# A graph layer's two hops: the edges of 14 of 25 destination spans packed into ten gathered tiles per block

## What was changed

The first 14 spans' edges of a block, which are distinct rows anywhere in those spans, are now put into ten tiles of 128, with no regard to span. All ten are fetched by indirect DMA. The other 11 spans (14 to 24) are cells fetched by products. So a block has 11 product cells and 10 fetched tiles, where it had 14 and 11.
To pack, a count of each cell's edges is taken ahead of the ranking (36 comparisons of 14 spans' keys on VectorE and 72 products), running sums of the counts are given to the ranking as a start, and ranks are taken modulo 128. After the tables are made, `pack` on VectorE picks, for each partition, the first, second, ... tenth filled place among its 14. If a block holds more than 1280 such edges, or a cell more than 128, the kernel takes its other, slow path, as it did before for a cell of more than 128. The order in a block is now product cell, fetched tile, ten times, and a last product cell. Some semaphores are shared with an earlier stage.

```diff
-BY_DMA = [J for J in range(1, NJ, 2) if J != 11]
-BY_PE = [J for J in range(NJ) if J not in BY_DMA]
-NP, NQ = len(BY_PE), len(BY_DMA)
-GROUP_AT = (0, 4, 8, 11, 14)
+
+PACKED, NQ = 14, 10
+BY_PE = list(range(PACKED, NJ))
+NP = len(BY_PE)
+COUNTED = ((0, 9), (9, PACKED))
+PK = 8192
+GROUP_AT = (0, 3, 6, 9, 11)
 GROUPS = len(GROUP_AT) - 1
-GROUP = 4
+GROUP = 3
...
         fetched = [words(work, D) for _ in range(RING)]
-        row_no = words(work, NQ * NT).rearrange("p (m b) -> p m b", b=NT)
+        row_no, fetch_src, fetch_w = [words(work, NQ * NT) for _ in range(3)]
...
+            def compare_keys(t, spans):
+
+                at_ = [P, spans, KEYS // 2, 2]
+                keys = iota[:, 0:KEYS].rearrange("p (a u) -> p a u", u=2).unsqueeze(1).to_broadcast(at_)
+                dve.tensor_tensor(hot_keys[t % HOTS][:, 0:spans * KEYS].rearrange("p (j a u) -> p j a u", j=spans, u=2), keys,
+                                  key_of[:, t, 0:spans].unsqueeze(2).to_broadcast(at_), ALU.is_equal).then_inc(hot_made, 1)
+
             def make_hot(t):
 
-                at_ = [P, NJ, KEYS // 2, 2]
-                keys = iota[:, 0:KEYS].rearrange("p (a u) -> p a u", u=2).unsqueeze(1).to_broadcast(at_)
                 if t >= HOTS:
                     dve.wait_ge(rank_mm, len(RANKED) * (t - HOTS + 2))
-                dve.tensor_tensor(hot_keys[t % HOTS].rearrange("p (j a u) -> p j a u", j=NJ, u=2), keys,
-                                  key_of[:, t].unsqueeze(2).to_broadcast(at_), ALU.is_equal).then_inc(hot_made, 1)
+                compare_keys(t, NJ)
...
+            for t in range(BT):
+                if t >= HOTS:
+                    dve.wait_ge(counted, t - HOTS + 1)
+                compare_keys(t, PACKED)
+            chain(dve.memset(base_f, 0.0))
+            chain(dve.memset(base_h, 0.0))
+            dve.wait_ge(counted, BT)
+            for r, (a, b) in enumerate(COUNTED):
+                counts = bank(5 + r, (b - a) * KEYS).rearrange("p (j a) -> p j a", a=KEYS)[:, :, 0:NT]
+                for J in range(a, b):
+                    chain(dve.tensor_tensor(base_f[:, J + 1, 0:NT], base_f[:, J, 0:NT], counts[:, J - a, :], ALU.add))
+                chain(dve.scalar_tensor_tensor(out=temp[0][:, 0:(b - a) * NT].rearrange("p (j a) -> p j a", a=NT), in0=counts,
+                                               scalar=P + 0.5, in1=ones[:, 0:1].unsqueeze(2).to_broadcast([P, b - a, NT]),
+                                               op0=ALU.is_gt, op1=ALU.mult, accum_out=tally[:, 2 + r:3 + r]))
+            chain(dve.scalar_tensor_tensor(out=temp[0][:, 0:NT], in0=base_f[:, PACKED, 0:NT], scalar=NQ * P + 0.5,
+                                           in1=ones[:, 0:1].to_broadcast([P, NT]), op0=ALU.is_gt, op1=ALU.mult,
+                                           accum_out=tally[:, 4:5]))
+            chain(dve.tensor_copy(base_i, base_f[:, 0:PACKED, :].rearrange("p j a -> p (j a)")))
+            chain(dve.tensor_scalar(base_i, base_i, P - 1, None, ALU.bitwise_and))
+            dve.tensor_copy(base_h[:, 0:PACKED * KEYS], base_i).then_inc(based, 1)
...
+            upto_ = slice(0, PACKED * BT)
+            chain(dve.tensor_scalar(temp[1][:, upto_], temp[0][:, upto_], P - 0.5, -float(P), ALU.is_gt, ALU.mult))
+            chain(dve.tensor_tensor(temp[0][:, upto_], temp[0][:, upto_], temp[1][:, upto_], ALU.add))
...
-            def number_rows():
-
-                for m, J in enumerate(BY_DMA):
-                    last = dve.tensor_scalar(row_no[:, m, :], dst_tab[:, J * NT:(J + 1) * NT], float(J * SPAN - 1), None, ALU.add)
-                last.then_inc(numbered, 1)
+            def pack():
+
+                dst_, src_, w_ = [of[:, 0:NK] for of in (dst_tab, src_tab, w_tab)]
+
+                def span(of, J):
+
+                    return of[:, J * NT:(J + 1) * NT]
+
+                def spans(of):
+
+                    return of.rearrange("p (j b) -> p j b", b=NT)
+
+                chain(dve.tensor_scalar(filled, dst_, 0.0, None, ALU.is_gt))
+                chain(dve.tensor_copy(span(upto, 0), span(filled, 0)))
+                for J in range(1, PACKED):
+                    chain(dve.tensor_tensor(span(upto, J), span(upto, J - 1), span(filled, J), ALU.add))
+                chain(dve.tensor_tensor(nth, upto, filled, ALU.mult))
+                chain(dve.scalar_tensor_tensor(out=packed, in0=src_, scalar=float(PK), in1=dst_, op0=ALU.mult, op1=ALU.add))
+                chain(dve.tensor_scalar(packed, packed, -1.0, None, ALU.add))
+                chain(dve.scalar_tensor_tensor(out=spans(packed), in0=span_no[:, 0:PACKED].unsqueeze(2).to_broadcast([P, PACKED, NT]),
+                                               scalar=float(SPAN), in1=spans(packed), op0=ALU.mult, op1=ALU.add))
+                for m in range(NQ):
+                    from_ = slice(m * NT, NK)
+                    for of, to, some in ((packed, packed_f, chosen[0]), (w_, fetch_w, chosen[1])):
+                        chain(dve.scalar_tensor_tensor(out=some[:, from_], in0=nth[:, from_], scalar=float(m + 1), in1=of[:, from_],
+                                                       op0=ALU.is_equal, op1=ALU.mult))
+                        chain(dve.tensor_reduce(span(to, m), some[:, from_].rearrange("p (j b) -> p b j", b=NT), AX_X, ALU.add))
+                chain(dve.tensor_copy(packed_i[0], packed_f[:, 0:NQ * NT]))
+                chain(dve.tensor_scalar(packed_i[1], packed_i[0], 13, P + P - 1, ALU.logical_shift_right, ALU.bitwise_and))
+                chain(dve.tensor_scalar(packed_i[2], packed_i[0], PK - 1, None, ALU.bitwise_and))
+                chain(dve.tensor_copy(fetch_src, packed_i[1]))
+                dve.tensor_copy(row_no, packed_i[2]).then_inc(numbered, 1)
...
-                dve.tensor_scalar(put_w[fetch_slot(q, m)], iota[:, 0:P], column(src_tab, BY_DMA[m], k, q),
-                                  column(w_tab, BY_DMA[m], k, q), ALU.is_equal, ALU.mult).then_inc(put_w_made, 1)
+                dve.tensor_scalar(put_w[fetch_slot(q, m)], iota[:, 0:P], column(fetch_src, m, k, q),
+                                  column(fetch_w, m, k, q), ALU.is_equal, ALU.mult).then_inc(put_w_made, 1)
...
-                for J in range(NJ):
-                    if J in BY_PE:
-                        p = BY_PE.index(J)
-                        if p in GROUP_AT:
-                            g = GROUP_AT.index(p)
-                            if g + 1 < GROUPS:
-                                pick_both(h, k, q, g + 1)
-                            else:
-                                pick_both(h, *next_block(k, q), 0)
-                        put_src(h, k, q, p + 1)
-                        lo(h, k, q, p)
-                    else:
-                        put_weight(h, k, q, BY_DMA.index(J) + 1)
-                    if J == 7 and is_block(*last_block(k, q)):
+                for p in range(NP):
+                    if p in GROUP_AT:
+                        g = GROUP_AT.index(p)
+                        if g + 1 < GROUPS:
+                            pick_both(h, k, q, g + 1)
+                        else:
+                            pick_both(h, *next_block(k, q), 0)
+                    put_src(h, k, q, p + 1)
+                    lo(h, k, q, p)
+                    if p < NQ:
+                        put_weight(h, k, q, p + 1)
...
-            number_rows()
             dve.wait_ge(w_added, NJ)
-            dve.wait_ge(consts_made, 13)
+            pack()
...
+                    mm = pe.matmul(bank(5 + r, (b - a) * KEYS), ones_h, hot_keys[t % HOTS][:, a * KEYS:b * KEYS],
+                                   start=(t == 0), stop=(t == BT - 1))
+                mm.then_inc(counted, 1)
+            pe.wait_ge(based, 1)
...
+                        pe.matmul(to, ident_h, base_h[:, cols], start=True, stop=True, skip_group_check=True)
+                    pe.matmul(to, before_big, hot_keys[t % HOTS][:, cols], start=False, stop=True,
...
             def hop_block(h, k, q):
-                for J in range(NJ):
-                    if J in BY_PE:
-                        p = BY_PE.index(J)
-                        gather(h, k, q, p + AHEAD)
-                        add_up(h, k, q, p)
-                    else:
-                        add_fetched(h, k, q, BY_DMA.index(J))
+                for p in range(NP):
+                    gather(h, k, q, p + AHEAD)
+                    add_up(h, k, q, p)
+                    if p < NQ:
+                        add_fetched(h, k, q, p)
 
```

More of the change, by code:

```diff
@@ L252, in gnn @@
         dst_turned = [w1_hi_all[:, 400 + k * P:400 + (k + 1) * P] for k in range(2)]
-        not_before, before_big, minus_big = [w1_hi_h[:, 1400 + k * P:1400 + (k + 1) * P] for k in range(3)]
+        not_before, before_big, minus_big, ones_h, ident_h = [w1_hi_h[:, 1400 + k * P:1400 + (k + 1) * P] for k in range(5)]
+        base_h = sum_h[:, 4000:4000 + NJ * KEYS]
+        base_f = sum_b[:, 2800:2800 + (PACKED + 1) * KEYS].rearrange("p (j a) -> p j a", a=KEYS)
```

(94 more changed lines are left out.)

## What the kernel has to compute

```python
h = relu(layernorm(x))
support = h @ weight
h1 = segment_sum(w[:, None] * support[dst], src, N)      # hop 1
h2 = segment_sum(w[:, None] * h1[dst], src, N)           # hop 2
x = x + relu(hw[0] * h1 + hw[1] * h2 + h)
# then a second graph layer: segment_sum(g[src], dst), four products with batch norm and ELU
```

## Where the time went without the edit

| what | value |
|---|---|
| time, median of 3 runs | 3856.2 us (3852.78 to 3865.36) |
| the profiled execution's own time | 3849.02 us |
| span of the profile | 3847.5 us |
| TensorE busy over the span | 3299.3 us (86%) |
| VectorE busy over the span | 3084.9 us (80%) |
| GpSimd busy over the span | 1261.5 us (33%) |
| 1000 to 1200 us, hop 1: TensorE, VectorE, GpSimd busy | 176.69, 171.81, 131.97 us of 200 |
| 1800 to 2000 us, hop 2: TensorE, VectorE, GpSimd busy | 176.79, 187.29, 123.70 us of 200 |
| granted TensorE clock there, share of full speed | 0.98 and 0.97 |

### Its profile

The page is one execution under the profiler, slowest core; times in us unless marked ns, Lnnn a source line. Parts: engine busy times, 40 slices in busy tenths (PEclk is TensorE's granted clock), DMA queues, the critical chain, the costliest instruction groups (busy, mean ns, idle before and its releaser), DMA issues.

```text
span 3847.5 us, 87984 instructions
## 1 busy us (share of the span) xinstructions
PE 3299.3 (86%) x21251; PEld 2918.7 (76%) x21251; DVE 3084.9 (80%) x9086; ACT 1706.5 (44%) x3731; POOL 1261.5 (33%) x1197
## 2 busy tenths in 40 slices
PE   4565688888888878888888879999999869989989
PEld 3334478888788867877877869999999748878877
DVE  5899988888888899999999987777777555548766
ACT  3100033333333344444444456666666435547656
POOL 1113366666667656666666620000000010001000
PEclk9788899999999989999999989999999979999999
DMA  4100055555455545555555510000000002233213
GB/s 122 34 1 2 2 145 145 140 143 145 132 145 146 136 129 152 146 146 146 144 145 151 145 48 2 1 1 1 1 1 1 23 7 93 92 124 103 95 59 123
DMA packets 191903, 338.08 MB, mean 88 GB/s; under 512 B 32932, under 2 KB 130108, under 8 KB 191612
## 3 DMA queue, kind: packets, MB, share of 16 engines
q1 hardware_dynamic: 139868, 193.92, 16.9%
q0 software_dynamic: 51744, 141.36, 13.9%
HBM read 283.55 MB, written 51.62 MB: 87 GB/s over the span
## 4 chain that ended last, share of the span: by engine, by line
PE 59%; DVE 21%; issue 8%; DMA 7%; ACT 2%; DVEq 2%; POOL 1%; POOLq 0%; SPq 0%; ACTq 0%
PE ps L1973 15%; PE ps L1895 9%; PE ps L1916 7%; DMA work<-far_table,work 6%; PE ps L1946 5%; PE ps L1948 5%; PE ps L1947 5%; PE ps L1961 4%; DVE sum_b_h L1311 3%; PE ps L1908 3%; DVE work_r L1414 2%; PE ps L1909 2%; PE ps L2087 2%; DVE work L1406 1%; DVE sum_b L1275 1%
## 5 line engine op out<-in xcount | busy, mean ns | idle before, releaser
L807 POOL DMA_INDIRECT work<-far_table,work x1078 | 1121.7, 1041 | 636.6 <-PE ps L1916 384.5
L934 ACT ACTIVATE work_r<-ps,edge_buf 128x256 fp32r<-128x256 f32 x1372 | 650.0, 474 | 1030.4 <-PE ps L1895 1004.7
L1895 PE MATMUL ps<-big_r,work_r 128*128 128x256 f32 x5292 | 1063.1, 323 | 26.0 <-DVE work_r L1384 25.3
L1895 PEld LDWEIGHTS ps<-big_r,work_r 128*128 128x128 f32 x5292 | 809.6, 192 | 98.2 <-issue 28.5
L1916 PE MATMUL ps<-work 128*128 128x256 f32 x2156 | 670.4, 393 | 92.1 <-DMA work<-far_table,work 76.6
L1973 PE MATMUL ps<-work_r,big_r 128*128 128x256 f32 x4900 | 739.7, 303 | 0.0
L1973 PEld LDWEIGHTS ps<-work_r,big_r 128*128 128x128 f32 x4900 | 677.1, 194 | 0.2 <-ACT work_r L1016 0.2
L1414 DVE SCALAR_TENSOR_TENSOR work_r<-ps,edge_buf,work_r 128x256 fp32r<-128x256 f32 x1372 | 654.1, 477 | 10.3 <-ACT work_r L934 3.6
L1016 ACT CAST work_r<-ps 128x256 fp32r<-128x256 f32 x1225 | 456.1, 372 | 296.7 <-PE ps L1961 295.2
L1908 PE MATMUL ps<-work_r 128*128 128x256 f32 x1372 | 406.0, 296 | 112.4 <-DVE work_r L1414 112.2
L1569 DVE TENSOR_SCALAR work_h<-iota,edge_buf 128x128 bf16<-128x128 bf16 x1225 | 311.1, 254 | 185.1 <-PE ps L1961 132.3
(11 more groups left out here) (186 smaller groups left out, 4119.6 us busy)
## 6 DMA issues: line engine op xcount, KB each, us to landing
work<-dst_rows SPq DMA_DIRECT2D x196, 256.0 KB
work<-dst_rows SPq DMA_DIRECT2D x196, 192.0 KB
z_dram<-sum_b SPq DMA_DIRECT2D x24, 964.0 KB, 4.1
sum_b<-z_dram SPq DMA_DIRECT2D x24, 964.0 KB, 5.4
work<-far_table,work POOLq DMA_INDIRECT x1078
far_table<-sum_b SPq DMA_DIRECT2D x50, 128.0 KB, 2.6
w<-x SPq DMA_DIRECT2D x49, 128.0 KB, 2.3
x_dram<-w_hi SPq DMA_DIRECT2D x49, 128.0 KB
```

Of the source, the lines that this page charges most:

```text
L807: pool.indirect_dma_start(fetched[s], None, far_table[h], bass.IndirectOffsetOnAxis(row_i[q % 2][:, m:m + 1], 0)).then_inc(rows_in[s], 16)
L934: act.activation(msgs[s][:, 0:D], bank(s, D), ACT.Copy, scale=column(w_tab, BY_PE[p], k, q)).then_inc(hi_made, 1)
L1895: mm = pe.matmul(bank(s, D), pick[g % 2][b][:, j * P:(j + 1) * P], halves_r[:, 2 * J + b, x, :], start=(b, x) == of[0], stop=(b, x) == of[-1])
```

## Forecast, written ahead of the run

No single engine was taken as the hops' limit; the ring of four buffers gave less than the engines' work allowed, so 15.6 us per block. 3856 - 206 (hops) + 60 (preparation) = 3710 us, range 3635 to 3785 us.

## On the chip

Faster: a run takes 2.8% less time than it did.

The changed kernel takes 3745.45 us (median of 4 runs, 3744.8 to 3749.99), beside 3854.49 us for the kernel before: a ratio of 0.9715, 95% interval 0.9694 to 0.9736, 109 us less. The profiled execution's span fell from 3847.5 to 3743.3 us, 104 us.

A forecast was written before the change was run, and what follows sets the result against it.

The forecast's parts named there:

- The hops would give 206 us: Two hops of 49 blocks: 2.1 us saved per block, times 98 blocks, is 206 us.
- 2.1 us per block in both hops alike: Each block of either hop: from 17.7 us to 15.6 us, 2.1 us saved.
- The ring of four buffers: Fetched-row buffers in the hops: ten fetches take 16.1 us at worst, about 14 with landings near 4 us; 15.6 us taken.
- the worst turn of 6.4 us: One ring buffer's turn: issue 1.07 us, landing up to 4.88 us, product 0.43 us; 1.6 us per fetch.
- TensorE's and VectorE's work would not hold a block above some 15 us: Hops: TensorE loses 2.6 of 14.8 us per block, VectorE about as large a share; neither holds a block above 15 us.
- The preparation grows by 60 us: Ahead of the hops on VectorE: counting some 20 us with products, sums 8, packing 25 and 10; together about 60 us.
- The forecast's 0.6 us: Packing in the preparation: 40 operations on 450 elements in the mean, near 0.6 us each, 25 us.
- The 5 us to be hidden: Preparation: about 5 us hidden behind the load of the tables.
- A slower kernel by scattered rows: Hops: rows over 14 spans land later, buffer's turn 7.1 us, block stays 17.7 us, kernel 3916 us; slower 0.08.

## Looking back

### Why the prediction came out

The main cause of the measured 109 us: a block of the hops has three product cells and one indirect fetch fewer, which shortened the two hops by 180 us (1755.4 to 1575.2 us between the first and the last fetch), and the packing that makes it possible put 68.5 us before them. The parts are told apart by a kernel with an eleventh fetched tile of no effect: with it the hops took 1648.5 us, so that the fetch is worth some 73 us and the cells, together with the new order of cells and tiles in a block, some 107 us.

Point by point:

- *The hops would give 206 us, the preparation take 60 us, 3710 us in all.* The mechanism was right and both sums were too kind: it was 180 and 68.5 us, and 3745.45 us in all, inside the range of 3635 to 3785 us. That it came so near is partly luck: of the 103 us forecast for each hop, hop 1 gave 26 more and hop 2 52 less, and the two misses partly cancel.
- *2.1 us per block in both hops alike.* This is the mis-sized term. Hop 1 gave 2.64 us per block (129.3 us over 49), hop 2 only 1.04 us (50.9 us). A block's product cells are picked in four groups, each with its own load of indices. In hop 2 the SyncE queue issues, in program order, a load (of x) that waits until VectorE has closed the block before, and behind it the indices of the block's fourth group. Before and after, these indices are asked for 1.2 us after that close. In the old order of a block VectorE had more steps between the close and the pick of the fourth group (the comparison that makes its one-hot matrices), which came 5.0 us after the close; now VectorE is there after 3.2 us, and it waited for the indices in each of 38 blocks (55.1 us), and TensorE for picks 106 us. With that one load moved behind the indices, the kernel took 3692.0 us, 53 us less, and hop 2 771.6 us instead of 836.8, 2.4 us per block less than before the change. The kernel before had the same order of loads, but in 700 us of its hop 2 VectorE waited only 1.6 us for indices and TensorE 1.0 us for picks. The prediction looked at the hops' work and at the ring, and not at what else is issued once per block.
- *The ring of four buffers lets the gain through only in part: 15.6 us per block, with more frequent waits for rows.* For hop 1 the mechanism is shown: TensorE's waits for rows rose from 31.2 to 57.1 us in 500 us, and with eight buffers they were 0.6 us, hop 1 fell from 15.1 to 14.2 us per block, and the kernel took 3702.58 us. Its size was less than the worst turn of 6.4 us suggested, and what limits behind it is again picks that come late. For hop 2 it did not hold: with eight buffers that hop stayed (836.8 and 830.4 us).
- *TensorE's and VectorE's work would not hold a block above some 15 us.* TensorE's pair of a cell and a tile still takes 1.14 us, 12 us for ten pairs and a lone cell; hop 1 at 15.1 us is that plus waits. VectorE is busy 14.2 us per block of hop 2, so the step holds there too, but with less than a microsecond to spare.
- *The preparation grows by 60 us.* Counting was 16.9 us (20 forecast with its products) and the sums 8 us (8 forecast, a figure that no row gave). The packing was 42.9 us where 35 were forecast, and its 40 long operations make the difference: they took 32 us where 25 were forecast. The 20 sums over the spans read numbers 49 words apart and took 0.96 us each in the mean, 1.30 us for 686 numbers; the 20 products took 0.64 us each. The forecast's 0.6 us had been taken from a reduction of 416 numbers that lie together in PSUM. That the stride is what makes the sums dearer is likely but not shown. The 5 us to be hidden were not: `pack` starts 8.7 us late because it waits for weights that GpSimd is still adding.
- *A slower kernel by scattered rows.* It did not come: with every fetch among the first 256 rows the kernel took 3759.29 us, 14 us more and not less, and TensorE waited 60.4 us for rows in 500 us of hop 1, where it waited 57.1 us with scattered rows.

What stays open: the waits for picks that are left in both hops once their first holders are removed, and 7.6 us more after the last fetch. VectorE's own work is the likeliest holder of those picks (busy 500.0 of 550 us in hop 2 with the load moved, 443.5 of 500 us in hop 1 with eight buffers), but no run took work from it there.

### What to carry to other kernels

When the work of a loop's turn shrinks, list everything that is issued once per turn, with its place in the queue's program order: a load that stands behind a wait can keep its distance in time (here 1.2 us), while its reader has moved nearer (5.0 to 3.2 us). Price the turn for each loop by itself, even if the loops share their code, and look for the next limit behind the one that is removed: here eight buffers in place of four gained 0.8 us per block, and then the picks held it. Work that prepares a cheaper loop runs at full price if nothing else has work in that time: here it took 68.5 of 180 us.

### What the runs showed of the hardware

Sums on VectorE of numbers that lie 49 words apart, 49 sums in one instruction, took 1.30 us for 686 numbers (14 to a sum) and 0.58 us for 245 (5 to a sum), 1.6 ns for each further number; the elementwise product over the same numbers took 0.87 and 0.42 us, 1.0 ns for each. The cost of the sum rises in steps: sums over 13 and over 14 numbers took 1.30 us, over 11 and over 12 took 1.14 us. The Trainium skill, "SBUF — State Buffer", section "Door 1: The DMA port swizzle", states that SBUF is read in lines of 16 bytes and that each access that crosses to a new line pays a penalty; with a stride of 196 bytes each number is on another line, and the trace agrees in direction, 1.6 beside 1.0 ns. A sum of numbers that lie together in SBUF was not run beside it; the reduction that prepares the ranks, a maximum over numbers that lie together in PSUM, took 0.591 us for 416 and 0.648 us for 468, 1.1 ns for each further number.

An indirect fetch of 128 rows of 1 KB cost GpSimd 0.95 us (median) with 0.30 us before the next where nothing else held it, whether its rows were scattered over 14 spans or lay among 256 (medians 0.946 us both).
